# Row tiles in pairs on the two halves of TensorE's array, with a reordered start

## The diff under test

- Row tiles go in pairs. z2 of a pair puts one row tile on each column half of the array, over all 16 slices of the contraction. z3 of a pair contracts 64 rows for each row tile, on one row half of the array each, two matmuls of different row tiles alternating; it comes in two calls per pair, one for each 1024 columns of the output. The order on TensorE and of the work on ScalarE, VectorE, GpSimd and the DMA queue of SyncE is laid out anew for pairs, and `xT` has 4 buffers in place of 3.
- Start: the rows `Dv` and `bias` are loaded ahead of the weight tiles; the first row tile and the weight tiles wait until the small matrices have landed, the row tile for the two rows as well. `wbr` is loaded by SyncE behind the first row tile, in place of by ScalarE.
- In the weight stage the two passes of the moments stand at two successive weight tiles, the row maxima and scalings of row tiles 0 and 1 stand two weight tiles later, and the moments and row maximum of row tile 2 and the z2 and rounding of row tile 1 are done there too.

```diff
--- before.py
+++ after.py
...
 NU = 6
-NX = 3
+NX = 4
 SR = 8
...
+        zcount = lambda c, h: 4 * (c // 2) + 2 * h + c % 2 + 1
...
         def _(sync):
             def uload(c):
...
+            sync.wait_ge(sm_ld, 32)
+            sync.wait_ge(row_ld, 32)
             uload(0)
+            sync.dma_start(out=wbrS[:], in_=wbr_h.rearrange("(t p) n -> p t n", p=128)
+                           ).then_inc(wbr_ld, 16)
             uload(1)
...
             uload(3)
-            for c in range(C):
-                if c + 4 < C:
-                    if c == 0:
-                        sync.wait_ge(p_wt, NT)
-                    if c == 1:
-                        sync.wait_ge(a_wq, NT)
-                    uload(c + 4)
-                if c + 2 < C:
-                    transpose(c + 2)
+            sync.wait_ge(p_wt, NT)
+            sync.wait_ge(a_wq, NT)
+            for a in range(0, C - 2, 2):
+                if a + 4 < C:
+                    uload(a + 4)
+                transpose(a + 2)
+                transpose(a + 3)
+                if a + 5 < C:
+                    uload(a + 5)
             for k, (lo, hi) in enumerate(PARTS):
...
                              ).then_inc(sm_ld, 16)
-            scalar.dma_start(out=wbrS[:], in_=wbr_h.rearrange("(t p) n -> p t n", p=128)
-                             ).then_inc(wbr_ld, 16)
...
             def evict(done, dst, src):
...
-            def moments(c):
+            def msum(c):
                 scalar.wait_ge(u_ld[c % NU], ring(c, NU))
                 if c >= 1:
...
+            def msquare(c):
                 scalar.wait_ge(a_sum, c + 1)
...
+            def moments(c):
+                msum(c)
+                msquare(c)
...
             def xnorm(c):
...
-            def z2evict(c):
-                scalar.wait_ge(p_z2, 2 * c + 2)
-                if c >= 2:
-                    scalar.wait_ge(p_z3, 2 * (c - 2) + 2)
-                scalar.activation(out=z2sb[:, c % 2, :], in_=zps[:, 0:128] if c else ffnps[:, 1024:1152],
+            def z2evict(p):
+                scalar.wait_ge(p_z2, 2 * p + 2)
+                if p >= 2:
+                    scalar.wait_ge(p_z3, 4 * (p - 2) + 4)
+                scalar.activation(out=z2sb[:, p % 2, :], in_=zps[:, 0:128] if p else ffnps[:, 1024:1152],
                                   func=ACT.Identity).then_inc(a_z2, 1)
...
-            def zevict(c):
+            def zevict(c, h):
                 if c >= 2:
                     scalar.wait_ge(d_out, c - 1)
-                for h in range(2):
-                    scalar.wait_ge(p_z3, 2 * c + h + 1)
-                    scalar.activation(out=zs[:, c % 2, h * 1024:(h + 1) * 1024],
-                                      in_=zps[:, h * 1024:(h + 1) * 1024], func=ACT.Identity,
-                                      scale=st(c, XS)).then_inc(a_zs, 1)
+                scalar.wait_ge(p_z3, zcount(c, h))
+                scalar.activation(out=zs[:, c % 2, h * 1024:(h + 1) * 1024],
+                                  in_=zps[:, (c % 2) * 1024:(c % 2 + 1) * 1024], func=ACT.Identity,
+                                  scale=st(c, XS)).then_inc(a_zs, 1)
...
             def silu(c):
...
             scalar.wait_ge(d_cst, 7)
+            FIRST = {1: 0, 5: 1, 10: 2}
             for oc in range(NT):
-                if oc == 1:
-                    moments(0)
-                if oc == 5:
-                    moments(1)
+                if oc in (1, 5, 10):
+                    msum(FIRST[oc])
+                if oc in (2, 6, 11):
+                    msquare(FIRST[oc - 1])
                 quant(oc)
                 if oc >= 1:
...
                                 "p (a b) -> p a b", a=4))
-                if oc == 9:
+                if oc == 10:
                     z2evict(0)
...
             xnorm(0)
-            for c in range(C):
-                zevict(c)
-                if c >= 1:
-                    silu(c - 1)
-                if c + 2 < C:
-                    moments(c + 2)
-                if c + 1 < C:
-                    xnorm(c + 1)
-                    z2evict(c + 1)
+            xnorm(1)
+            for a in range(0, C, 2):
+                zevict(a, 0)
+                if a >= 1:
+                    silu(a - 1)
+                if a + 3 < C:
+                    moments(a + 3)
+                zevict(a + 1, 0)
+                if a + 4 < C:
+                    moments(a + 4)
+                zevict(a, 1)
+                silu(a)
+                zevict(a + 1, 1)
+                if a + 2 < C:
+                    xnorm(a + 2)
+                    z2evict(a // 2 + 1)
+                    xnorm(a + 3)
             for k, (lo, hi) in enumerate(PARTS):
...
             def rnd(c):
-                vector.wait_ge(p_z2, 2 * c + 2)
+                vector.wait_ge(p_z2, 2 * (c // 2) + 2)
                 sl = xT[:, c % NX, :, :].rearrange("p a b -> p (a b)")
...
-            def ssum(c):
+            def dterm(c):
                 vector.wait_ge(a_xn, c + 1)
...
+            def ssum(c):
                 vector.wait_ge(d_t, c + 1)
-                vector.wait_ge(a_zs, 2 * c + 2)
+                vector.wait_ge(a_zs, zcount(c, 1))
                 vector.tensor_add(out=zs[:, c % 2, :], in0=zs[:, c % 2, :],
...
                 if oc >= 2:
                     wevict(oc - 2)
-                if oc == 1:
+                if oc == 3:
                     rowmax(0)
-                if oc == 2:
+                if oc == 4:
                     scaled(0)
-                if oc == 5:
+                if oc == 7:
                     rowmax(1)
-                if oc == 6:
+                if oc == 8:
                     scaled(1)
-                if oc == 9:
+                if oc == 10:
                     rnd(0)
+                    rnd(1)
+                if oc == 12:
+                    rowmax(2)
             wback(NT - 1)
...
             wevict(NT - 1)
-            for c in range(C):
-                if c >= 1:
-                    yhalf(c - 1, 1)
-                ssum(c)
-                if c >= 1:
-                    gate(c - 1)
-                yhalf(c, 0)
-                if c + 2 < C:
-                    rowmax(c + 2)
-                if c + 1 < C:
-                    rnd(c + 1)
-                if c + 2 < C:
-                    scaled(c + 2)
+            for a in range(0, C, 2):
+                b = a + 1
+                if a >= 1:
+                    yhalf(a - 1, 1)
+                if a + 2 < C:
+                    scaled(a + 2)
+                if a >= 1:
+                    gate(a - 1)
+                yhalf(a, 0)
+                if b + 2 < C:
+                    rowmax(b + 2)
+                dterm(a)
+                if b + 2 < C:
+                    scaled(b + 2)
+                yhalf(a, 1)
+                ssum(a)
+                dterm(b)
+                gate(a)
+                yhalf(b, 0)
+                if a + 2 < C:
+                    rnd(a + 2)
+                    rnd(b + 2)
+                ssum(b)
+                if a + 4 < C:
+                    rowmax(a + 4)
             for k, (lo, hi) in enumerate(PARTS):
                 if k >= 1:
...
                     if t == NT - 1:
...
-            def z2(c):
-                tensor.wait_ge(x_tr[c % NX], ring(c, NX))
-                if c >= 1:
-                    tensor.wait_ge(a_zs, 2 * (c - 1) + 2)
+            def z2(p):
+                for c in (2 * p, 2 * p + 1):
+                    tensor.wait_ge(x_tr[c % NX], ring(c, NX))
+                if p >= 1:
+                    tensor.wait_ge(a_zs, 4 * (p - 1) + 4)
                 for t in range(NT):
-                    h = 64 * (t % 2)
-                    mm = tensor.matmul(zps[h:h + 64, 0:128] if c else ffnps[h:h + 64, 1024:1152],
-                                       wbr2[:, t, :], xT[:, c % NX, t, :],
-                                       start=(t < 2), stop=(t >= NT - 2))
-                    if t >= NT - 2:
-                        mm.then_inc(p_z2, 1)
-            def z3(c):
-                tensor.wait_ge(a_z2, c + 1)
-                if c >= 1:
-                    tensor.wait_ge(a_zs, 2 * (c - 1) + 2)
-                for og in range(4):
-                    mm = tensor.matmul(zps[:, og * 512:(og + 1) * 512], z2sb[:, c % 2, :],
-                                       wcm16[:, og * 512:(og + 1) * 512], start=True, stop=True)
-                    if og % 2 == 1:
-                        mm.then_inc(p_z3, 1)
+                    for k in range(2):
+                        h = 64 * k
+                        mm = tensor.matmul(zps[h:h + 64, 0:128] if p else ffnps[h:h + 64, 1024:1152],
+                                           wbr2[:, t, :], xT[:, (2 * p + k) % NX, t, :],
+                                           start=(t == 0), stop=(t == NT - 1))
+                        if t == NT - 1:
+                            mm.then_inc(p_z2, 1)
+            def z3(p, h):
+                if h == 0:
```

(67 more changed lines are left out.)

## What the kernel has to compute

```python
def reference(u, A_factors, W_b_rank, W_b_state, W_c_rank, W_c_model, D_vec, weight, bias):
    xn = layernorm(u)                                  # (8, 4096, 2048) float32
    state = xn @ W_b_rank @ W_b_state                  # 2048 -> 64 -> 256
    state = apply_butterfly(state, A_factors)          # 8 levels of 2x2 factors
    s = state @ W_c_rank @ W_c_model + D_vec * xn      # 256 -> 64 -> 2048
    w_scale = clip(max(abs(weight), axis=1), 1e-8) / 127
    w_q = clip(round(weight / w_scale), -128, 127)
    x_scale = maximum(max(abs(xn), axis=2) / 127, 1e-12)
    x_q = clip(round(xn / x_scale), -128, 127)
    g = silu((x_q @ w_q.T) * x_scale * w_scale + bias) # 2048 x 2048
    return u + s * g
```

## The kernel as it stood

| | before |
|---|---|
| median of 3 runs | 616.18 us (615.75 to 618.18) |
| profiled execution | 615.55 us, span of the core shown 613.9 us |
| spans of the 8 cores | 610.8 to 613.9 us |
| TensorE busy (matmul) | 538.2 us (88%) |
| VectorE busy | 489.9 us (80%) |
| ScalarE busy | 376.9 us (61%) |
| DMA | 102.41 MB, mean 167 GB/s |

### One profiled run, no edit

The page is one execution under the profiler, slowest core; times in us unless marked ns, Lnnn a source line. Parts: engine busy times, 40 slices in busy tenths (PEclk is TensorE's granted clock), DMA queues, the critical chain, the costliest instruction groups (busy, mean ns, idle before and its releaser), DMA issues.

```text
span 613.9 us, 8642 instructions; the slowest of 8 cores (610.8 to 613.9 us)
## 1 busy us (share of the span) xinstructions
PE 538.2 (88%) x3008; PEld 262.0 (43%) x3008; DVE 489.9 (80%) x539; ACT 376.9 (61%) x336; POOL 62.6 (10%) x88
## 2 busy tenths in 40 slices
PE   0227385599999999999999999999999999999995
PEld 0026253444444444444444444444444444444442
DVE  0578897678888888888888888888888888888855
ACT  0277766866666666666666666666666666666621
POOL 3011110001111111111111111111111111111100
PEclk9999677689999999999999999999999999999999
DMA  8838496236565565566567566565566566543414
GB/s 250 238 137 219 154 289 230 69 78 141 173 176 167 175 170 171 172 170 169 173 176 171 167 172 176 167 177 168 175 177 168 170 176 171 171 157 104 104 68 138
DMA packets 81052, 102.41 MB, mean 167 GB/s; under 512 B 70322, under 2 KB 70386, under 8 KB 70898
## 3 DMA queue, kind: packets, MB, share of 16 engines
q1 hardware_dynamic: 71600, 51.39, 35.2%
q0 software_dynamic: 6992, 49.82, 22.1%
q10 hardware_dynamic: 2418, 0.66, 0.5%
HBM read 52.05 MB, written 33.55 MB: 139 GB/s over the span
## 4 chain that ended last, share of the span: by engine, by line
PE 81%; DVE 10%; issue 3%; DMA 3%; ACT 2%; DVEq 0%; ACTq 0%
PE ffnps L530 71%; DVE wstat L331 4%; PE zps L519 4%; DMA wcrS<-Wcr 3%; PE zps L508 3%; PE tps L496 2%; DVE wT L348 1%; DVE stats L353 1%; DVE wq L342 1%; ACT zs L245 1%; DVE y L389 0%; ACT y L292 0%; ACT wq L205 0%; ACT wT L210 0%; DVE wstat L334 0%
## 5 line engine op out<-in xcount | busy, mean ns | idle before, releaser
L530 PE MATMUL ffnps<-wT,xT 128*128 128x512 f16 x2016 | 449.4, 381 | 0.0
L530 PEld LDWEIGHTS ffnps<-wT,xT 128*128 128x128 f16 x2016 | 195.8, 98 | 235.9 <-issue 5.1
L245 ACT ACTIVATE zs<-zps,stats 128x1024 f16<-128x1024 f32 x64 | 67.8, 1110 | 165.5 <-PE zps L519 165.5
L389 DVE SCALAR_TENSOR_TENSOR y<-ffnps,stats,brep 128x1024 f16<-128x1024 f32 x63 | 80.7, 1281 | 15.6 <-PE ffnps L530 15.5
L353 DVE TENSOR_REDUCE stats<-q 128x1 f32<-128x2048 f32 x32 | 72.9, 2278 | 8.9 <-ACT q L223 8.9
L410 DVE TENSOR_TENSOR ub<-zs,ub 128x2048 f32<-128x2048 f16 x31 | 71.1, 2293 | 3.6 <-DVE zs L407 0.5
L223 ACT ACTIVATE q<-ub,stats 128x2048 f32<-128x2048 f32 x32 | 64.1, 2004 | 3.0
L230 ACT ACTIVATE xn<-v,stats 128x2048 f16<-128x2048 f16 x32 | 63.6, 1987 | 0.0
L220 ACT ACTIVATE q<-ub 128x2048 f32<-128x2048 f32 x32 | 61.0, 1906 | 0.1
L496 PE MATMUL tps<-ident,wq 128*128 128x128 f16 x256 | 27.2, 292 | 37.4 <-DVE wq L342 37.1
L251 ACT ACTIVATE y<-y 128x2048 f16<-128x2048 f16 x31 | 59.1, 1908 | 0.0
(11 more groups left out here) (70 smaller groups left out, 228.4 us busy)
## 6 DMA issues: line engine op xcount, KB each, us to landing
ub<-u SPq DMA_DIRECT2D x32, 1024.0 KB, 7.9
out<-ub POOLq DMA_DIRECT2D x31, 1024.0 KB, 4.2
stg<-Wff POOLq DMA_DIRECT2D x16, 1024.0 KB, 7.0
wbrS<-Wbr ACTq DMA_DIRECT2D x1, 512.0 KB, 26.8
wcm<-Wcm POOLq DMA_DIRECT2D x2, 256.0 KB, 17.5
xT<-v SPq DMA_TRANSPOSE x32, 4.8
out<-ub SPq DMA_DIRECT2D x1, 512.0 KB, 3.6
out<-ub SPq DMA_DIRECT2D x2, 256.0 KB, 3.1
```

Of the source, the lines that this page charges most:

```text
L245: scalar.activation(out=zs[:, c % 2, h * 1024:(h + 1) * 1024], in_=zps[:, h * 1024:(h + 1) * 1024], func=ACT.Identity, scale=st(c, XS)).th ...
L389: vector.scalar_tensor_tensor(out=y16[:, c % 2, h * 1024:(h + 1) * 1024], in0=ffnps[:, h * 1024:(h + 1) * 1024], scalar=st(c, XS), in1=bre ...
L530: mm = tensor.matmul(ffnps[:, og * 512:(og + 1) * 512], xT[:, c % NX, t, :], wT[:, t, og * 512:(og + 1) * 512], start=(t == 0), stop=(t == ...
```

## Timing with the edit

The kernel now needs 0.8% less time.

The changed kernel takes 611.17 us, the kernel before 615.96 us in the same set of runs: a ratio of 0.992 (95% interval 0.9903 to 0.9937). That is 0.8% faster, 26 us above the forecast of 585 us and outside its range of 573 to 599 us. The spans of the eight cores are 604.4 to 609.2 us, before 610.8 to 613.9 us.

A forecast was written before the change was run, and what follows sets the result against it. VectorE, starting late, sets the pace until about 120 us, then TensorE is the limit. From 616.2 us, 13.8 for the pairs and 17 for the start come off: 585.4, predicted 585 us, range 573 to 599.

The forecast's parts named there:

- The small loads first: Start: small loads alone land near 5 us instead of 20, so VectorE's weight work begins about 15 us sooner.
- took back 3 us for the weight stream and for `wbr` together: Start: weight stream wants more than 250 GB/s, later `wbr` can hold TensorE's second weight tile; 3 us taken back.
- the steady part: Pairs on TensorE: z3 costs 0.86 instead of 1.73 us per pair; 16 pairs save 13.8 us.
- its sentence on the slower end: Row halves do not overlap and z2 waits 3 us for its second row tile at 15 pairs: 644 us; slower 0.05.
- Splitting the two passes: Start: separating the two passes removes most of a 4.36 us wait and a similar one at row tile 0, about 5 us.
- the new work: Start: the maximum of row tile 2 and the second rounding cost 3 us.
- The turn to the pairs: Copies and z2 between z3 and the large product, 2.12 + 1.06 us, leave the path: 3 us saved.
- The prediction's condition, that row halves overlap: z3 on TensorE: if row halves overlap as column halves do, a pair costs 0.86 instead of 1.73 us.
- 14 in the forecast: Start: the gain expected before the first z3, 14 us.

## Afterwards

### Why the prediction was wrong

**The main cause.** The kernel became 0.8% faster and not 5% above all because two places in its start now wait for transfers that the change issues later or needs earlier. The first and larger is the load of `wbr` (`W_b_rank`): with this one load put back on ScalarE's queue, ahead of the large loads, the kernel took 601.9 us in place of 611.2. The second is z2 of the first pair, which stands just ahead of weight tile 10 and needs row tile 1 transposed: with it, and the pieces of work that go with it, three weight tiles later as well, the kernel took 596.7 us. Together that is 14.5 of the 26 us by which the forecast missed; the rest is told under "What is left".

**The small loads first: right by itself, and paid back at once.** The prediction had VectorE's work begin 15 us earlier, on an estimate of 5 us for the landing of the small loads that named no row; the first butterfly step moved by 14.6 us (20.34 to 5.79 us). It then took back 3 us for the weight stream and for `wbr` together. That term failed. VectorE waits 5.6 us for weight tiles, where it waited for none, and 11.4 us behind `wbr`: 17 us. The prediction had seen that `wbr` starts later and could hold TensorE, but not worked out when. The page before gave 26.8 us to landing for an issue at 3.7 us. Issued at 6.3 us, behind a row tile and beside four weight tiles, it took 32.5 us and landed at 39 us, while the first weight tile has been transposed by 28 us and TensorE's next instruction needs `wbr`; the 26.8 us of before would have given 33 us, late as well. With all loads in their old order, and the pairs kept, the kernel took 610.7 us. So the new order gives nothing as it stands, and 8.8 us once `wbr` is put back.

`wbr` is 2048 rows of 256 bytes. Issued at 2.8 us, ahead of all large loads, it took 5.8 us to land; beside the large loads it took 26.8 to 33.7 us, on ScalarE's queue behind the small matrices (26.8 and 27.1) as on SyncE's behind a row tile (32.5 and more). In the changed kernel the first four weight tiles, issued within 2.2 us of it and each twice its size, took 17.0 us (median); row tile 1, 1 MB behind it on the same queue, 34.5 us. The Trainium skill, "DMA: Bandwidth & Descriptors", section "Queues, rings and completion order", says that a DMA engine takes turns between its queues packet by packet. The landing times do not speak against that, but whether it is the short rows that make this load late no run here shows, as none varied their length.

**The second late transfer was not in the sum at all.** z2 of a pair needs both row tiles. On the slowest core row tile 1 is scaled by 75.9 us; SyncE's transpose is issued from 76.0 to 83.4 us and its result is there at 91.4, 15.4 us after the scaling, where the median transpose takes 4.3 us to land. VectorE's rounding stands behind z2 and waits 9.07 us, before 1.05. So it is on three of the eight cores; on the other five TensorE waits for no transposed row tile there, and VectorE 3.3 to 3.6 us. The trace before already had such transposes: of the two in the weight stage one took 10.4 and one 16.0 us to land on the core shown. The prediction looked for late transposes in the steady part, in its sentence on the slower end, and not in the weight stage, where the same dependence is new. In the steady part z2 did not wait. The change also scales row tile 1 two weight tiles later than before; no run put that back, which might free the same place.

**VectorE's balance up to the first z3** on the slowest core of each kernel, from its waits and its instructions (the wait for z2 is the term of three cores, as said):

| term | us |
|---|---|
| first butterfly step earlier | -14.6 |
| waits for weight tiles | +5.6 |
| wait behind `wbr` | +11.4 |
| other waits for ScalarE's rounding of the weight | +4.3 |
| waits for the second pass of the first moments (2.9 + 4.4 before, none after) | -7.3 |
| wait for z2 ahead of the rounding | +8.0 |
| waits for transposed weight tiles | -2.9 |
| maximum of row tile 2, second rounding | +3.2 |
| sum (measured: first z3 from 118.4 to 126.0 us) | +7.7 |

Two terms of the prediction hold in it. Splitting the two passes took 7.3 us of waits away (forecast: 5), and the new work costs 3.2 us (forecast: 3). But with the old load order the first z3 came 4.3 us later than in the kernel before, so the new places of the work lose more than the split gains; by the waits of that run they lose it at z2 and at the load of row tile 2.

**The longest wait was not the one that set the time.** ScalarE waits 8 to 12.5 us for row tile 2 at the same place. With that row tile loaded ahead of the transposes the wait was gone on all cores and the time was 612.9 us. On the slowest core TensorE has the first half of the product of row tile 0, 8.8 us, between z2 and the next weight tile, and this runs until 102.9 us, while ScalarE's and VectorE's work on that weight tile, behind the load, is done at 100.4 us; so it is z2's own wait that moves the end. With the load moved, VectorE on the slowest core waits 4.3 us for transposed weight tiles, where it waited 1.7. On the four cores where z2 then waited for no transposed row tile the first z3 did come earlier, but they do not set the time.

**The turn to the pairs was too large in the sum.** The prediction took off 3 us, as z3 and the large product now follow each other. 1.7 us came (22.2 to 20.5 us). The copies did leave the path, but there is a new chain: ScalarE normalizes two row tiles before it copies z3 and takes the moments of row tile 3, and z2 of the second pair waits 1.5 us, on the other cores up to 2.2, for that row tile.

**The steady part came as forecast in kind, and too large in size.** The forecast was 0.86 us less per pair, 13.8 us in all; a pair became 0.66 us shorter, and the stretch 10.7 us. Two z3 calls of 0.54 us replace two of 0.86: 0.64 us, where half the time, 0.43, was assumed. z2 costs 1.01 us per pair in place of 2 x 0.57, the large product 27.94 in place of 27.84. The prediction's condition, that row halves overlap, fits the trace, which starts two of the four matmuls together. That it takes neighbours on different halves is not borne out: with both matmuls of one row tile ahead of both of the other, the pair took the same 30.04 us.

**What is left.** With `wbr` put back and z2 later the kernel stands at 596.7 us, 11 us above the forecast. On the slowest core the first z3 starts 9.5 us earlier than before, against 14 in the forecast (its waits for weight tiles are 6.2 us). The turn gives 0.4 of 3, as z2 of the second pair waits 3.1 us there. The rest gives 8.6 of 13.8; the first half of the product in it takes 8.4 us in place of 7.1, at a mean granted clock of 0.84 of full speed, so partly at the lower of the two levels (1.2 and 2.4 GHz). By the spans that is 18.5 us gained of 30.8.

### What to carry to other kernels

When a load is put behind others, work out when it lands against the instruction that needs it, on the engine that runs in order: here a load of 512 KB took about five times as long beside large ones. When work is paired, look for the place where the pair needs its second member for the first time, above all in the start, where nothing runs ahead. Of several waits at one place the longest need not be the one that sets the time; ask what the engine would do next if it were gone, and ask it on the slowest core and on the others.

### What the runs showed of the hardware

The same 512 KB load took 5.8 us to land when issued ahead of the large loads, and 26.8, 27.1, 32.5 and 33.7 us beside them, in four kernels. Four matmuls over 64 rows, on the two row halves, take 0.54 us in the chain and four over 128 rows 0.86, and the order in which the halves are taken changes nothing in the 30.04 us of a pair. The issue of one transpose held SyncE's queue for 7.35 us in the start, so that a load behind it could not be issued; the two transposes in the start took 13.0 and 15.2 us to land on that core, the median one 4.3 us.
